# A twelve-stage decoder on one core: weights loaded a stage earlier, first steps not held for prepared weights, output stored in pieces

### What does this kernel compute?

```python
x = LN(x + causal multi-head attention(x))                 # L0_attn, 16 heads of 8
x = LN(x + cross attention(x, ctx))                        # L0_xattn
x = LN(x + quantised ffn with a 3-tap depthwise conv(x))   # L0_ffn, 128 -> 512 -> 128
x = LN(x + linear attention block(x))                      # L1_attn
x = LN(x + masked cross attention(x, ctx))                 # L1_xattn
x = LN(x + 8 routed experts, 2 per token, gated(x))        # L1_ffn
x = LN(x + rwkv of 4 inner layers(x))                      # L2_attn
x = LN(x + attention to ctx with padded lengths(x))        # L2_xattn
x = LN(x + 8 routed experts, 2 per token(x))               # L2_ffn
x = LN(x + attention with a relative bias(x))              # L3_attn
x = LN(x + joint attention(x, ctx))                        # L3_xattn
x = LN(x + 16 slot experts with gather and combine(x))     # L3_ffn
```

### What was edited?

- A class `Early` holds the SBUF tiles of a later stage's weights in a scope of its own, with one semaphore. `load` issues the loads from the SyncE stream of an earlier stage, `wait` is called by the later stage's engines. L0_attn's SyncE loads the weights of L0_xattn, L0_ffn, L1_attn and L1_xattn (with its 1 MB mask) behind its wait for the context; rwkv's loads L2_xattn's (the lengths now with one DMA); L2_ffn's loads L3_attn's; L3_attn's loads L3_xattn's behind its own bias; the slot MLPs' loads combine's ahead of its first wait. This adds seven scopes, so seven more clears with a barrier: four behind L1_xattn, one behind L2_xattn, two behind L3_xattn, and one at the very end.
- Both routers and L2_ffn's bias are loaded with the later constants in L0_attn and stay in SBUF; VectorE copies the router at the start of the expert stages.
- The first steps no longer wait for prepared weights. In `mha` the projections wait for the loads alone, the output bias' matmuls stand ahead of the first tile's outputs and its copy ahead of the first normalisation; the bias table has a semaphore of its own, waited for at the first addition, and in L0_attn it is issued behind the first piece of x. In L0_ffn the first tokens' turn and range stand ahead of the weight chain, and the prepared weights are waited for at the first expand. L1_attn, L2_xattn and L3_xattn wait for them at the first output projection.
- The output is stored in 16 pieces of 256 KB from combine's SyncE stream, each when its tile is closed. The last block is gone, and the barriers of combine and of the experts' scope come behind the last store.
- In the last part of `routed_experts` the variance's key goes from 4.0 to 5.5, rstd's from 5.0 to 6.4, close's from 6.6 to 8.0.

```diff
+class Early:
+    def __init__(self, nc, ctx, name, **parts):
+        s = Scope(nc, ctx, name)
+        self.tile = {n: s.sb(n, shape, dt) for n, (shape, dt, _) in parts.items()}
+        self.source = {n: source for n, (_, _, source) in parts.items()}
+        self.loaded = s.sem("loaded")
+    def load(self, sp):
+        for n, source in self.source.items():
+            sp.dma_start(self.tile[n][:], source).then_inc(self.loaded, 16)
+    def wait(self, eng):
+        eng.wait_ge(self.loaded, 16 * len(self.tile))
...
             if arriving is not None:
                 x_loaded, rest_loaded, d = arriving
                 for q, piece_loaded in enumerate(x_loaded):
                     c = slice(q * T // X_PIECES, (q + 1) * T // X_PIECES)
                     sp.dma_start(xres[:, c], d["xT"][:, c]).then_inc(piece_loaded, 16)
+                    if q == 0:
+                        sp.dma_start(bias_sb[:], bias).then_inc(bias_loaded, 16)
...
-                sp.wait_ge(rest_loaded, 16 * (len(LATER) + 4))
+                for n in ROUTERS:
+                    sp.dma_start(k[n][:], d[n]).then_inc(rest_loaded, 16)
+                sp.dma_start(k["L2_ffn_bg"][:], d["L2_ffn_bg"].to_broadcast([P, 8])).then_inc(rest_loaded, 16)
+                sp.wait_ge(rest_loaded, 16 * (len(LATER) + 4 + len(ROUTERS) + 1))
+
+            for stage in ahead:
+                stage.load(sp)
...
-            pe.wait_ge(loaded, 16 * n_loads)
-            pe.wait_ge(weights, 1)
-            if has_wo:
-                pe.matmul(ps[:, 7, 0:1], W[3][:], column("bv"), start=True, stop=False)
-                pe.matmul(ps[:, 7, 0:1], k["center"][:], b_in[:], start=False, stop=True).then_inc(bo_mm, 1)
...
-            pe.wait_ge(bo_ready, 1)
+            wait_weights(pe)
+
+            def output_bias():
+                to = ps[:, 7, CT:CT + 1]
+                if has_wo:
+                    pe.wait_ge(weights, 1)
+                    pe.matmul(to, W[3][:], column("bv"), start=True, stop=False)
+                    pe.matmul(to, k["center"][:], b_in[:], start=False, stop=True).then_inc(bo_mm, 1)
...
             def outputs(t):
                 u = t % 2
+                if t == 0:
+                    output_bias()
...
-            act.wait_ge(bo_ready, 1)
+            act.wait_ge(bk_ready, 1)
...
                     dve.wait_ge(s_mm[half], t + 1)
+                    if t == 0:
+                        dve.wait_ge(bias_loaded, 16)
...
             def normalise(t):
+                if t == 0:
+                    dve.wait_ge(bo_mm, 1)
+                    dve.tensor_copy(bo[:], ps[:, 7, CT:CT + 1]).then_inc(bo_ready, 1)
+                    dve.wait_ge(bo_ready, 1)
...
             def expand(half):
                 def step(t):
+                    if t == 0 and half == 0:
+                        pe.wait_ge(w_ready, 1)
...
+            token_range(0)
+            early.wait(dve)
             dve.wait_ge(w_total, 1)
...
-            staggered(NQ, 2.7, (1.4, gather_sum), (4.0, variance))
+            staggered(NQ, 2.7, (1.4, gather_sum), (5.5, variance))
...
-            staggered(NQ, 2.7, (0, weigh), (3.3, square), (5.0, rstd))
+            staggered(NQ, 2.7, (0, weigh), (3.3, square), (6.4, rstd))
...
-            dve.wait_ge(small_loaded, 16 * n_small)
+            dve.tensor_copy(wide[:, P:P + NE], k[name + "_router"][:])
...
-            staggered(NQ, 2.7, (0, mix), (6.6, close))
+            staggered(NQ, 2.7, (0, mix), (8.0, close))
...
             def project_out(t):
                 pe.wait_ge(on_ready, t + 1)
+                if t == 0:
+                    pe.wait_ge(wo_ready, 1)
...
         @block.sync
         def _(sp):
+            ahead.load(sp)
             for e in range(HELD, NE):
...
         @block.sync
         def _(sp):
-            for tile, n in zip(W, "qkvo"):
-                sp.dma_start(tile[:], d["L3_ffn_c_W" + n]).then_inc(loaded, 16)
-            sp.dma_start(diag[:], d["const_half_rows"]).then_inc(loaded, 16)
+            for q in range(OUT_PIECES):
+                c = slice(q * T // OUT_PIECES, (q + 1) * T // OUT_PIECES)
+                sp.wait_ge(closed, (q + 1) * NT // OUT_PIECES)
+                sp.dma_start(out[:, c], k["x"][:, c]).then_inc(stored, 16)
+            sp.wait_ge(stored, 16 * OUT_PIECES)
...
-        with nc.Block() as block:
-            @block.sync
-            def _(sp):
-                for q in range(4):
-                    c4 = slice(q * T // 4, (q + 1) * T // 4)
-                    sp.dma_start(out[:, c4], k["x"][:, c4]).then_inc(stored, 16)
-                sp.wait_ge(stored, 64)
```

More of the change, by code:

```diff
@@ L200, in mha @@
         bias_sb = s.sb("bias", [P, 16 * S]) if bias is not None else None
-        mask_sb = s.sb("mask", [P, T], U8) if rowmask is not None else None
+        mask_sb = early.tile["mask"] if rowmask else None
         Qt, Kt = s.sbs("Qt", [P, CT]), s.sbs("Kt", [P, CT])
@@ L224, in mha, with wait_weights @@
         PERIOD, place = at
+        def wait_weights(eng):
+            if early is None:
+                eng.wait_ge(loaded, 16 * len(w))
+            else:
+                early.wait(eng)
         def column(n):
@@ L266, in _ @@
         def _(sp):
-            for tile, part in zip(W, w):
-                sp.dma_start(tile[:], part).then_inc(loaded, 16)
-            if bias is not None:
-                sp.dma_start(bias_sb[:], bias).then_inc(loaded, 16)
-            if rowmask is not None:
-                sp.dma_start(mask_sb[:], rowmask).then_inc(loaded, 16)
+            if early is None:
+                for tile, part in zip(W, w):
+                    sp.dma_start(tile[:], part).then_inc(loaded, 16)
+            if bias is not None and arriving is None:
+                sp.dma_start(bias_sb[:], bias).then_inc(bias_loaded, 16)
             if arriving is not None:
@@ L1145, in _ @@
         def _(dve):
-            dve.wait_ge(loaded, 96)
+            early.wait(dve)
             dve.tensor_scalar(bq1[:], cc("bq"), 1.0, None, ALU.add)
@@ L2342, in _ @@
         def _(dve):
-            dve.wait_ge(loaded, 80)
+            early.wait(dve)
             dve.tensor_copy(lengthf[:], length[:]).then_inc(mask_steps, 1)
@@ L3090, in slot_combine @@
         s = Scope(nc, ctx, "L3_combine")
-        W = [s.sb(f"w{j}", [P, P]) for j in range(4)]
-        diag = s.sb("diag", [P, 8])
+        W, diag = [early.tile[f"w{j}"] for j in range(4)], early.tile["diag"]
         w_mean, bo, b_in = (s.sb(n, [P, 1]) for n in ("w_mean", "bo", "b_in"))
@@ L3148, in _ @@
         def _(pe):
-            pe.wait_ge(loaded, 80)
+            early.wait(pe)
             for j, sem in ((1, k2_mm), (2, v2_mm)):
@@ new lines, in program @@
+        routed_experts(nc, k, d, "L1_ffn")
+        with ExitStack() as middle:
+            padded = Early(nc, middle, "L2_xattn_early", w=([P, P], F32, d["L2_xattn_W"]),
+                           iota_q=([P, 1], F32, d["const_iota_q"]), iota_k=([P, S], F32, d["const_iota_k"]),
+                           length=([P, S], I32, d["lengths"]))
+            rwkv(nc, k, d, ahead=(padded,))
+            padded_attention(nc, k, d, col, padded)
+        with ExitStack() as back:
+            relative = Early(nc, back, "L3_attn_early", **weights("L3_attn_W", "qkv"))
+            routed_experts(nc, k, d, "L2_ffn", ahead=(relative,))
+            joint = Early(nc, back, "L3_xattn_early",
+                          wo=([P, 4, P], F32, d["L3_xattn_Wo"].rearrange("(a p) o -> p a o", p=P)),
+                          **{n: ([P, 4 * P], F32, d["L3_xattn_" + w]) for n, w in (
+                              ("wq", "Wq1"), ("wk1", "Wk1"), ("wk2", "Wk2"), ("wv1", "Wv1"), ("wv2", "Wv2"))})
+            mha(nc, k, "L3_attn", False, "qkv", c(bq="L3_attn_bq", bk="L3_attn_bk", bv="L3_attn_bv"),
+                DH ** -0.5, PLACES["relative"], has_wo=False, bias=d["L3_attn_bias"], early=relative, ahead=(joint,))
+            joint_attention(nc, k, joint, col)
@@ L3396, in constants @@
+        stored = s.sem("stored")
+        slot_experts(nc, k, d, col, out, stored)
 def constants():
```

246 lines of the change are left out of this document (111 added, 135 removed).

### What does the profiler show before the change?

How to read it: one execution, slowest core, us unless ns; L and a number is a source line. 1 busy time by engine, 2 the same in 40 slices (tenths; PEclk the granted TensorE clock), 3 DMA queues, 4 the chain that set the end, 5 groups by cost and what they waited for, 6 DMA issues and landing times. The chain is left out here.

```text
span 4993.9 us, 101269 instructions
## 1 busy us (share of the span) xinstructions
PE 4483.5 (90%) x37623; PEld 2954.1 (59%) x37623; DVE 3497.6 (70%) x5384; ACT 3088.7 (62%) x5449; POOL 1543.2 (31%) x1948
## 2 busy tenths in 40 slices
PE   8989968798978997999999999679979989999887
PEld 6767746565757774444444443466656757777664
DVE  8977767466865335989999995653349966666747
ACT  5766667475665334888888887652247844444355
POOL 4434434213424771000000000037726622222326
PEclk9999989898989998999999999889989999999989
DMA  2000000000021113000000000301130000000110
GB/s 82 2 4 2 2 5 1 4 1 12 2 70 33 52 52 113 1 1 1 1 1 1 1 1 6 118 26 52 53 90 2 2 14 2 1 2 2 55 54 35
DMA packets 122746, 119.54 MB, mean 24 GB/s; under 512 B 19360, under 2 KB 104353, under 8 KB 120993
## 3 DMA queue, kind: packets, MB, share of 16 engines
q1 hardware_dynamic: 104864, 77.38, 5.0%
q0 software_dynamic: 17408, 35.69, 2.5%
HBM read 82.60 MB, written 30.41 MB: 23 GB/s over the span
## 5 line engine op out<-in xcount | busy, mean ns | idle before, releaser
L2242 POOL TENSOR_TENSOR L_xattn_E<-L_xattn_E,L_xattn_rz 128x256 f32<-128x256 f32 x16 | 10.2, 637 | 1276.7 <-DVE L_xattn_rz L2397 1276.7
L1335 POOL DMA_INDIRECT L_ffn_xg<-L_ffn_xrows,L_ffn_take x272 | 264.0, 971 | 317.5 <-DVE L_ffn_take L1619 235.3
L1395 PEld LDWEIGHTS L_ffn_ps<-L_ffn_down,L_ffn_mT 128*128 128x128 f32 x1904 | 247.5, 191 | 105.6 <-issue 79.3
L1341 POOL DMA_INDIRECT L_ffn_yrows<-L_ffn_yo,L_ffn_put x272 | 269.1, 989 | 94.5 <-issue 58.5
L1377 PE MATMUL L_ffn_ps<-L_ffn_up,L_ffn_xT 128*128 x544 | 258.6, 557 | 21.2 <-issue 9.2
L2483 POOL TENSOR_TENSOR L_xattn_E<-L_xattn_E,L_xattn_rz 128x1024 f32<-128x1024 f32 x64 | 123.9, 1935 | 477.8 <-DVE L_xattn_rz L2701 477.8
L1395 PE MATMUL L_ffn_ps<-L_ffn_down,L_ffn_mT 128*128 x1904 | 259.4, 276 | 2.5 <-DVE L_ffn_yo L1641 1.3
L1802 PE MATMUL L_attn_ps<-L_attn_mix,L_attn_wck 128*128 128x512 f32 x512 | 240.6, 592 | 0.0
L1818 PE MATMUL L_attn_ps<-L_attn_rl,L_attn_wcv 128*128 128x512 f32 x512 | 240.6, 592 | 0.0
L1478 ACT ACTIVATE L_ffn_mT<-L_ffn_ps 128x512 f32<-128x512 f32 x136 | 81.2, 597 | 237.9 <-PE L_ffn_ps L1386 237.9
L1630 DVE TENSOR_TENSOR L_ffn_m<-L_ffn_b,L_ffn_ps 128x512 f32<-128x512 f32 x136 | 93.6, 688 | 185.1 <-PE L_ffn_ps L1377 185.1
(11 more groups left out here) (607 smaller groups left out, 13302.1 us busy)
## 6 DMA issues: line engine op xcount, KB each, us to landing
L_ffn_row_hot<-L_ffn_yrows SPq DMA_DIRECT2D x32, 256.0 KB, 2.9
L_ffn_col_hot<-L_ffn_yrows SPq DMA_DIRECT2D x32, 256.0 KB, 3.3
L_ffn_w<-in_L_ffn_e_W SPq DMA_DIRECT2D x32, 256.0 KB, 4.5
L_ffn_xrows<-L_ffn_xtok SPq DMA_DIRECT2D x42, 192.0 KB, 2.1
L_ffn_xg<-L_ffn_xrows,L_ffn_take POOLq DMA_INDIRECT x272, 2.5
L_ffn_yrows<-L_ffn_yo,L_ffn_put POOLq DMA_INDIRECT x272, 2.3
main_x<-in_xT SPq DMA_DIRECT2D x8, 512.0 KB, 7.6
main_ctx<-in_ctxT SPq DMA_DIRECT2D x4, 1024.0 KB, 11.5
```

The lines of the kernel that those rows point to most:

```text
L1335: pool.indirect_dma_start(xg[t % RING][:], None, xrows, bass.IndirectOffsetOnAxis(ap=take[:, t:t + 1], axis=0)) \
L1341: pool.indirect_dma_start(yrows, bass.IndirectOffsetOnAxis(ap=put[:, t:t + 1], axis=0), yo[t % RING][:], None).then_inc(scattered[t % RING ...
L1395: g = pe.matmul(ps[1][:, 3, 0:P], mT[u][0:rows[a], a * P:(a + 1) * P], down[0:rows[a], bass.ds(at + a * P, P)], start=(a == 0), stop=(a == ...
```

### How long did it take before?

| | us |
|---|---|
| runs | 4992.86, 4991.06, 4987.13 (median 4991.06) |
| the profiled execution, its own time | 4995.66 |
| its span, from the first to the last instruction | 4993.9 |

### What happened to the run time?

Run time went down by 1.5%.

The median of the changed kernel is 4916.7 us (4908.6 to 4921.6 in four runs) against 4992.0 for the kernel before in the same runs: 75 us less, ratio 0.985 with a 95% interval of 0.983 to 0.987. The forecast was 4921. The profiled execution spans 4917.9 us, 76.0 less than before.

The account below looks back on a forecast made before the run. TensorE was taken as busy 4483.5 of 4993.9 us, with the gain at stage borders where it idles. Starts −57.1, end −8.3, additions +3.9 and experts −8.4 summed to −69.9, giving a 4921 us median, range 4905 to 4940.

Parts of the forecast that it names:

- The starts: Stage borders: loads and weight preparation no longer hold the first work; −57.1 us summed over eleven starts.
- rival 1: Experts' reorder gives nothing and starts are partly held by table load, memsets or VectorE's weight chain: 4939 us, chance 0.20.
- each stage's end follows its start: All shortened stages: the time won at the start is kept, inner lengths unchanged within 1 us.
- rival 2: At shortened starts TensorE's clock stays up and first work goes twice as fast: about 4911 us, chance 0.13.
- The experts' last part: L1_ffn and L2_ffn: variance moved behind the next sums, tiles 3.4 us apart instead of 3.63; −8.4 us together.
- the fill: First tiles of the experts' last part, where the array is slow: about −1 to −1.9 us more.
- The end: Last close to span end: output stored in pieces, 5.3 us instead of 13.6; −8.3 us.
- the store: At the end, the last 256 KB piece: 2.9 us like a 256 KB load, plus 0.1 for the issue.
- The clears: Stage borders: seven more clears with a meeting, 0.42 us each; +2.9 us, between 0 and 5.
- The bias matmuls: Four attention stages: two matmuls, about 0.25 us each, move into the first tile; +1.0 us (0 to 2).
- signs of being wrong: Whole kernel: starts shorten but stages lengthen, squares stay 3.63 us apart, or mean clock moves by more than 0.003.
- rival 4: Long stages: shifted phases lower the mean clock, 47 us per 0.01; 5006 us at 0.937, chance 0.02.

Follow-up runs that it names:

- the matmuls without use: Changed kernel plus four overwritten matmuls ahead of the first scores in L0_xattn, L1_xattn, L3_attn and two ahead of L2_xattn's first turn: 4911.6 us.
- the old order: Changed kernel with the three old keys in the experts' last part (variance 4.0, rstd 5.0, close 6.6): 4932.0 us.

### Why was the prediction right?

**The starts** went as the rows said. The stretches shortened to about the meeting plus what the sum had kept: L1_xattn −9.05 from the stretch (forecast −9.0), L0_xattn −5.24 (−5.2), L2_xattn −4.23 (−4.2), L0_ffn −6.51 (−6.5), L0_attn −1.81 (−1.9), L3_xattn −8.95 (−8.8), combine −4.72 (−4.7). The load as the thing waited for was right each time, and the table load, memsets and VectorE's chain were hidden, so rival 1 is out: none of these starts is held by the next thing.

**What a start gives is not always kept.** L0_xattn got 5.24 us at its start and was 2.8 shorter at its end; L2_xattn got 4.23 and kept 2.2. The prediction's step that each stage's end follows its start was wrong there. The runs show what took the rest, or most of it: TensorE's clock in the fill, since the matmuls without use gave 3.1 and 5.3 us back. Looked at in stretches of 1 us, L2_xattn's slow clock went on to 3129 before and to 3093 after, which is 11 and 16 us behind the first mask addition. This is rival 2 with its sign turned: in the profile of the changed kernel the beginning did run at full clock in L0_xattn, and the clock fell behind a pause of 2.45 us inside the first tile. The Trainium skill ("TensorE: Matmul & The Clock Gate", on loop structure) names the long wait for a DMA as what makes the array cold. Here the trace agrees for the long waits (0.50 as the mean of four of the seven starts in the earlier trace rows); but in the changed kernel the clock also fell with no wait for a DMA, after TensorE had been idle for 2.50 us at the border, had worked, and had been idle for 2.45 us again. L1_xattn kept all of its gain and L3_attn 5.1 of 5.65 us; why they lost nothing to the clock isn't shown.

**The experts' last part** was right in its mechanism and its period (3.4 forecast, 3.35 measured) and too small in its size: 8.4 forecast, 12.7 between the two profiles, 11.4 against the old order. The mis-sized term is the fill. The prediction names 1 to 1.9 us for it, but its totals of 4.7 and 3.7 leave 1.6 in L1_ffn and 0.6 in L2_ffn (with 1.9 and 1 the sum would be 9.1): the first interval between squares shrank by 3.6 and 1.9. The other 14 intervals gave 3.9 in each stage, where 3.5 was taken, and 0.3 went back behind the last square, where 0.4 was taken. The 3.6 holds some luck, since against the old order it was 1.9 there too.

**The end** was 4.35 us instead of the 5.3 forecast (5.2 by the forecast's own terms). The mis-sized term is the store: 2.0 us from issue to landing, where the row of a 256 KB load gave 3.0 with its issue. The four clears took 2.3, where 2.2 was forecast. The Trainium skill's 2.6 ("DMA: Bandwidth & Descriptors", on the anatomy of one DMA), an estimate here, since that section is on DMAs issued by GpSimd and this store is SyncE's, was nearer than the row and still 0.6 too long.

**The clears** at the borders cost 3.6 us against 2.9, 0.40 to 0.65 each against 0.42. **The bias matmuls**, +1.0 in the sum, can't be seen in any stage (two at 0.25 in four stages would be 2.0; and L3_attn, which has no output weight, has only one).

Against the forecast's −69.9 the span gave −76.0: 5.9 more in the two expert stages (4.3 of it in the order; L2_ffn's part ahead of the last one is 2.2 shorter, which no run explains), 1.0 at the end, 1.0 for bias matmuls that cost nothing visible, 4.4 less in the two fills, and 2.6 more in the other stages (rwkv −1.1 and the MLPs −1.4 among them), which lies inside the scatter between profiles. So the forecast was near partly by luck, because misses of both signs met.

**Two of the signs of being wrong came.** Inner lengths were to be unchanged within 1 us, and weren't in L0_xattn, L2_xattn and L2_ffn. And the mean clock was to move by 0.003 at most, and moved by 0.007, from 0.955 to 0.962 (0.960 to 0.965 in the profiles of all kernels with the early weights). At rival 4's price of 47 us for each 0.01 that would be 33 us of the gain. It wasn't: TensorE's busy time fell by only 8.0 us (4483.5 to 4475.5). The mean is taken over the whole span, and worked out from it (twice the missing share, times the span) the time at 0.50 fell from about 449 to 374 us, most of it time in which TensorE waited. So a change that takes out waits raises the mean without making the work much faster, and that price doesn't hold for it. The slower outcome (a mean lower by 0.015 or more) didn't come.

### What carries over to other kernels?

Read every border between stages as a stretch of its own, from the last instruction that counts to the first: 57 us of gain were there (the clears took 3 to 4 back), in waits that no table of totals shows. Where a pipeline has several engines in a loop over tiles, write the loop out with its handovers and divide by the tiles that it spans; that gave 3.4 us a tile, and named the step (the mix) whose move gave another 16 us in all. And where a start was made earlier, look at TensorE's clock in the first tiles: in two of the stages here the slow fill took back 2 to 2.4 us of what the start had gained.
